# The MLP's token shift: TensorE transposes against on-chip transfers of whole rows

## The chip, the core and the metric

The kernel runs on one core of a Trainium2 chip. The core has TensorE (PE; matmuls and transposes, and PEld, its weight loads), VectorE (DVE), ScalarE (ACT), GpSimd (POOL) and SyncE (SP, which here issues DMAs only). The first four compute; each works through its own instructions in order, and semaphores order them among each other. The metric is the device time of one launch in microseconds.

## The reference

Sixteen sequences of 512 tokens with 128 channels go through a state-space layer and then through two layers of windowed attention, each with a gated MLP. `x` is fp32 throughout.

```python
def shift_token(t):
    t1, t2 = jnp.split(t, 2, axis=-1)
    t2 = jnp.pad(t2, ((0, 0), (1, 0), (0, 0)))[:, :-1]
    return jnp.concatenate([t1, t2], axis=-1)

def _layer(x, wqkv, qs, ksc, wo, lg, lb, w1, b1, w2, b2):
    h = shift_token(x)
    q, k, v = jnp.split(h @ wqkv, 3, axis=-1)
    ...                       # l2 norm, rotary, attention in windows of 64
    x = x + o @ wo
    h = shift_token(x)
    mu = h.mean(-1, keepdims=True)
    var = h.var(-1, keepdims=True)
    h = (h - mu) / jnp.sqrt(var + 1e-05) * lg + lb
    h = h @ w1 + b1
    a, g = jnp.split(h, 2, axis=-1)
    h = a * jax.nn.gelu(g, approximate=False)
    return x + h @ w2 + b2

x = x + _layernorm(ssd(_layernorm(x)))
x = x + _layernorm(two_layers(_layernorm(x)))
```

The token shift keeps the first 64 channels of a token and takes the other 64 from the token before it. It stands twice in a layer: before the projections, and before the MLP's LayerNorm. The change is about the second.

## The kernel before

A sequence lies in SBUF as 128 partitions of four blocks: token `128 m + p` is row `p`, block `m`. Two sequences (z = 0 and 1) are under way at a time. Three threads of steps are interleaved: attention (with the state-space layer between), MLP, and projections (qkv). The list `PASS` names the steps of one round over two sequences, 754 of them, with four MLPs: in thread order (1,1), (0,0), (1,0), (0,1), as (z, layer). `FIRST` fills the pipeline, `PASS` runs six times, `FINAL` empties it. `ORDER`, `FIRST_ORDER` and `FINAL_ORDER` are written out by hand as numbers of steps in these lists. Each engine runs over the whole order and takes the steps that are its own; so the order sets the sequence on every engine and on SP's queue, and semaphore counts set the waits.

The steps around the MLP's shift, with the lines of the profile:

- `wo_add` (DVE, L1123): adds the output projection to the residual, one block at a time, into `xres[z]` (SBUF).
- `x_turn` (PE, L625): four 128 x 128 transposes of `xres[z]` into the PSUM tile `pM`, half 0, so that channels lie on partitions. It waits for `wo_add` and for the MLP before (`resid`), which used `pM`.
- `x_lo` (ACT, L830, into `hM`) copies the 64 first channels out of `pM`; `x_hi` (DVE, L986) copies the other 64 one column later, which is the shift.
- `turn_h` (PE, L632): four transposes of `hM` back into `pM`, half 1, tokens on partitions again.
- `ln_stats` (DVE, L997, L1000), `ln_rstd` (POOL, L1197, L1198), `ln_apply` (DVE, L1011, four operations of 128 x 128): LayerNorm, from `pM` into `hn`. The same steps with kind "o" normalise the last output, from `xres` into `outb`, both in SBUF, twice a pass.
- `turn_hn` (PE, L637), `ln_affine` (ACT, L858), then `up_g`, `gelu`, `up_a`, `gate` in three chunks (L644, L866, L651, L1037), `down` (L657) and `resid` (L1042).
- `resid_bias` (POOL, L1226): residual plus bias. Its other wide operations are `rope_add` (L1233), `p_norm` (L1238) and `qk_scale` (L1247), 128 x 512 each.
- On SP: `v_shift` (L556) and `v_next` (L561) move 64 rows of 2 KB from `v_odd` to `v_even`, both in SBUF; `load` (L521) and `store` (L572) move sequences.

Of the kernel before, what the change touches and what calls it, by code (L numbers as in the profile page):

```python
# [99 lines left out]
def mlp_steps(z, layer):  # L100

    s = [(n, z, layer, 0) for n in ("x_turn", "x_lo", "x_hi", "resid_bias", "turn_h")]
    s += ln_steps(z, layer, "h")
    s += [(n, z, layer, 0) for n in ("turn_hn", "ln_affine")]
    s += [(n, z, layer, j) for j in range(CHUNKS) for n in ("up_g", "gelu", "up_a", "gate")]
    return s + [("down", z, layer, 0), ("resid", z, layer, 0)]
# [52 lines left out]
def ssd_done(first, z, again):  # L159
# [42 lines left out]
]  # L202
FIRST_ORDER = [
# [75 lines left out]
def build(nc, x, w_xproj, dt_bias, a_log, d_skip, wqkv, q_scale, k_scale, wo, ln_g, ln_b, w1, b1, w2, b2, const, out):  # L279
# [9 lines left out]
    with ctx:  # L289
# [105 lines left out]
        def semaphore(name):  # L395
            return ctx.enter_context(nc.semaphore(name))
# [897 lines left out]
```

## Time and profile before

| | us |
|---|---|
| median of 3 runs (1711.51 to 1712.63) | 1712.63 |
| the profiled execution | 1714.6 |
| its span, first to last instruction | 1712.8 |
| PE busy in the span | 1521.4 (89%) |
| DVE busy | 1181.7 (69%) |
| ACT busy | 1243.4 (73%) |
| POOL busy | 1184.3 (69%) |

The rows of the trace stand in a section of their own below. Busy time of PE counts matmuls whose ends are modelled; they are pipelined, so a matmul's recorded duration is longer than the slot that it takes in a dense stream. A group of the same line counts overlapping instructions once. Idle time before an instruction is named after what ended it. The chain is followed back from the last instruction, at each step to what released it or to the instruction before it on its engine. Durations of POOL are rough.

### The profile page before, as it was taken

The page shows a single profiled execution, that of the slowest core. Times are in us where ns is not written, and L with a number is a line of the kernel's source. Part 1 is how long each engine was busy: PE and PEld are TensorE (multiplying, and loading weights), DVE is VectorE, ACT ScalarE, POOL GpSimd, SP SyncE. Part 2 cuts the span into 40 slices and gives each one's busy share as a digit, 9 for nine tenths or more (in the row PEclk, how much of TensorE's full clock was granted, in tenths as well). Part 3 has the DMA queues.
Part 4 walks back from the last instruction along what each step waited for, and adds up shares of the span by engine and source line. Part 5 has one row for each costly group of instructions (what it writes and reads, how often), then busy time and mean ns, then how long its engine had stood idle before and what let it go on. Part 6 is the DMA issues. An engine that isn't in the chain of part 4 may idle for free.

```text
span 1712.8 us, 43467 instructions
## 1 busy us (share of the span) xinstructions
PE 1521.4 (89%) x14993; PEld 1034.6 (60%) x14993; DVE 1181.7 (69%) x3157; ACT 1243.4 (73%) x3735; POOL 1184.3 (69%) x1220
## 2 busy tenths in 40 slices
PE   3589998999989999899999999899998999989995
PEld 2257556665666666576656665666656656557563
DVE  3566876767776777767777677776767677765663
ACT  1267767977689677886778777797778867787782
POOL 1586777667777497666885677866877759755671
PEclk9999999999999999999999999999999999999998
DMA  3010101101110010100101001110011001010110
GB/s 117 19 23 18 29 20 33 24 17 23 29 33 17 23 33 20 32 17 20 29 20 38 17 20 26 35 24 23 20 30 35 13 21 33 20 29 14 23 29 13
DMA packets 41761, 45.27 MB, mean 26 GB/s; under 512 B 7586, under 2 KB 26572, under 8 KB 41548
## 3 DMA queue, kind: packets, MB, share of 16 engines
q1 hardware_dynamic: 41548, 42.49, 10.4%
q8 instruction: 126, 2.06, 0.5%
q14 instruction: 87, 0.71, 0.1%
HBM read 8.92 MB, written 4.19 MB: 8 GB/s over the span
## 4 chain that ended last, share of the span: by engine, by line
PE 66%; DVE 13%; ACT 9%; issue 8%; POOL 4%; DMA 0%; SPq 0%; DVEq 0%; PEldq 0%; PEld 0%; ACTq 0%; POOLq 0%
PE pQ L670 11%; PE pO L778 6%; PE pT L765 6%; PE pQ L678 5%; PE pS L758 5%; PE pO L785 5%; PE pM L657 5%; PE pM L644 5%; PE pM L651 4%; ACT probs L920 3%; DVE rs L1057 3%; PE pQ L696 2%; PE pS L748 2%; PE pQ L687 2%; DVE rot L1054 2%
## 5 line engine op out<-in xcount | busy, mean ns | idle before, releaser
L1233 POOL TENSOR_TENSOR rot<-rot,rs 128x512 f32<-128x512 f32 x256 | 324.3, 1270 | 148.2 <-DVE rs L1057 148.2
L1238 POOL TENSOR_TENSOR probs<-probs,rl 128x512 f32<-128x512 f32 x256 | 266.3, 1044 | 174.8 <-DVE rl L1114 174.8
L920 ACT ACTIVATE probs<-pS,nmx 128x128 f32<-128x128 f32 x1024 | 362.1, 377 | 30.9 <-DVE nmx L1109 29.8
L1247 POOL TENSOR_TENSOR rot<-rot,rnorm 128x512 f32<-128x512 f32 x256 | 264.0, 1043 | 78.2 <-ACT rnorm L878 74.4
L670 PE MATMUL pQ<-wqkv_s,hT 128*128 128x512 f32 x512 | 270.5, 625 | 15.7 <-ACT qT L830 8.5
L1054 DVE TENSOR_TENSOR rot<-pQ,tab_c 128x512 f32<-128x512 f32 x256 | 175.6, 686 | 84.1 <-ACT sq L872 83.0
L872 ACT ACTIVATE sq<-pQ 128x512 f32<-128x512 f32 x256 | 153.1, 602 | 98.1 <-PE pQ L670 95.2
L920 ACT ACTIVATION_READ_ACCUMULATOR probs<-pS,nmx 128x1 f32 x1024 | 222.3, 217 | 0.0
L1109 DVE TENSOR_REDUCE nmx<-pS 128x4 f32<-128x512 f32 x256 | 171.9, 683 | 59.4 <-PE pS L758 58.3
L1057 DVE TENSOR_TENSOR rs<-pQ,tab_s 128x256 f32<-128x256 f32 x512 | 190.9, 415 | 0.0
L830 ACT ACTIVATE probsT<-pT 128x512 f32<-128x512 f32 x256 | 154.0, 601 | 40.2 <-PE pT L765 38.7
L765 PE MATMUL pT<-cst,probs 128*128 128x128 f32 x1024 | 158.9, 278 | 8.4 <-ACT probsT L830 5.1
L765 PEld LDWEIGHTS pT<-cst,probs 128*128 128x128 f32 x1024 | 117.3, 141 | 76.5 <-issue 48.4
L1063 DVE TENSOR_REDUCE ss<-sq 128x16 f32<-128x1024 f32 x128 | 154.4, 1206 | 2.0 <-ACT rnorm L878 0.8
L778 PEld LDWEIGHTS pO<-probsT,v_even 128*64 128x64 f32 x2048 | 107.7, 137 | 75.9 <-issue 57.0
L785 PEld LDWEIGHTS pO<-wo_s,oT 128*128 128x128 f32 x1024 | 127.5, 191 | 38.7 <-ACT oT L830 26.3
L678 PE MATMUL pQ<-wqkv_s,hT 128*128 128x512 f32 x256 | 138.7, 624 | 13.0 <-DVE rs L1057 12.9
L778 PE MATMUL pO<-probsT,v_even 128*64 128x64 f32 x2048 | 132.5, 227 | 16.9 <-ACT probsT L830 13.8
L785 PE MATMUL pO<-wo_s,oT 128*128 128x128 f32 x1024 | 138.4, 278 | 5.7 <-ACT oT L830 4.8
L758 PE MATMUL pS<-kT,qT 64*64 64x128 f32 x4096 | 135.1, 270 | 0.0
L670 PEld LDWEIGHTS pQ<-wqkv_s,hT 128*128 128x128 f32 x512 | 82.9, 191 | 75.8 <-issue 67.0
L758 PEld LDWEIGHTS pS<-kT,qT 64*64 64x64 f32 x4096 | 122.7, 133 | 8.3 <-issue 0.2
(129 smaller groups left out, 3054.4 us busy)
## 6 DMA issues: line engine op xcount, KB each, us to landing
v_even<-v_odd SPq DMA_DIRECT2D x224, 128.0 KB, 2.2
xin<-in_L_attn_x_dram SPq DMA_DIRECT2D x17, 256.0 KB, 3.2
out_dram<-outb SPq DMA_DIRECT2D x16, 256.0 KB, 2.6
wqkv_s<-in_L_ffn_wqkv_dram SPq DMA_DIRECT2D x2, 768.0 KB
cst<-const_dram SPq DMA_DIRECT2D x1, 960.0 KB, 4.6
w_s<-in_L_ffn_w_dram SPq DMA_DIRECT2D x2, 341.0 KB
wo_s<-in_L_ffn_wo_dram SPq DMA_DIRECT2D x2, 256.0 KB
w_s<-in_L_ffn_w_dram SPq DMA_DIRECT2D x4, 64.0 KB
```

The lines of the kernel that those rows point to most:

```text
L670: mm(pQ[:, a, :], hT[:, m * P:(m + 1) * P], wqkv_s[:, layer, a * INNER:(a + 1) * INNER], start=True, stop=True).then_inc(s_proj, 1)
L678: mm(pQ[:, a, :], hT[:, m * P:(m + 1) * P], wqkv_s[:, layer, 2 * INNER:3 * INNER], start=True, stop=True).then_inc(s_proj_v, 1)
L758: last = mm(pS[a:a + WIN, g, h * P:(h + 1) * P], qT[z][r:r + DH, h, lo:lo + WIN], keys, start=False, stop=h == 3, skip_group_check=True)
L765: last = turn(pT[:, h * P:(h + 1) * P], probs[:, (n - 1) % 2, h, :], ident)
L778: last = mm(pO[g * DH:(g + 1) * DH, c * P + row:c * P + row + WIN], values[:, m, 2 * c + g, :], probsT[:, g, c, row:row + WIN], start=True ...
L785: last = mm(pO[:, 0:D], oT[:, c, :], wo_s[:, layer, c, :], start=c == 0, stop=c == 3)
L920: last = activation(probs[:, (n - 1) % 2, h, :], pS[:, (n - 1) % 2, h * P:(h + 1) * P], ACT.Exp, bias=nmx[:, (n - 1) % 2, h:h + 1], accum_ ...
L1054: v.tensor_tensor(c, x, tab_c[:, layer, m, a, :].unsqueeze(1).to_broadcast([P, HEADS, DH]), ALU.mult)
L1057: last = v.tensor_tensor(o[:, :, lo:lo + hf], x[:, :, other:other + hf], table, ALU.mult)
L1233: g.tensor_tensor(rot[:, slot, a, :], rot[:, slot, a, :], rs[:, slot, a, :], ALU.add).then_inc(s_rope_add, 1)
L1238: g.tensor_tensor(pair, pair, rl[:, (n - 1) % 2, :].unsqueeze(2).to_broadcast([P, 4, P]), ALU.mult).then_inc(s_p_norm, 1)
L1247: g.tensor_tensor(x, x, scale, ALU.mult).then_inc(s_qk_scale, 1)
```

## The change

The steps `x_turn`, `x_lo`, `x_hi` and `turn_h` go, with the tile `hM` and four semaphores. A step `h_shift` on SP takes their place: three DMAs within SBUF copy the rows of `xres[z]` to a second tile `moved[z]`, each one row further: 112 rows, the next 15, and the last row of blocks 0 to 2 to row 0 of blocks 1 to 3. It waits for the four `wo_add` and for the transfers of the step before it. `xres` and `moved` of a sequence become two halves of one tile `rows[z]`, so that a view of 2 x 64 elements (`token_rows`) holds the 64 first channels of a row of `xres` and the other 64 of the row of `moved`. `ln_stats` and `ln_apply` of the MLP read this view instead of `pM`; `ln_stats` waits for the 48 increments of the three transfers. `turn_hn` now waits for `resid` of the MLP before, which `x_turn` did. The three orders are laid anew: `PASS` has 742 steps instead of 754. No other step computes anything else.

```diff
-    s = [(n, z, layer, 0) for n in ("x_turn", "x_lo", "x_hi", "resid_bias", "turn_h")]
+    s = [(n, z, layer, 0) for n in ("h_shift", "resid_bias")]
...
 ORDER = [
-    321, 0, 426, 318, 427, 1, 428, 2, 429, 430, 5, 320, 433, 319, 3, 322, 4, 9, 6, 431, 434, 437, 432, 438, 14,
...
+    0, 319, 1, 414, 416, 415, 417, 2, 418, 5, 318, 3, 421, 422, 4, 9, 419, 320, 423, 425, 6, 14, 10, 7, 426,
...
-        xres = [sb(f"xres{z}", [P, BLK, D]) for z in range(2)]
+        rows = [sb(f"rows{z}", [P, 2 * BLK * D]) for z in range(2)]
+        xres = [r[:, 0:BLK * D].rearrange("p (m d) -> p m d", m=BLK) for r in rows]
+        moved = [r[:, BLK * D:2 * BLK * D].rearrange("p (m d) -> p m d", m=BLK) for r in rows]
...
-        hM = sb("hM", [P, T])
...
+                    elif name == "h_shift":
+
+                        sp.wait_ge(s_h_shift, 48 * count.nth("h_shift", n - 1))
+                        sp.wait_ge(s_wo_add, count.nth("wo_add", 4 * (n - 1 + count.first)))
+                        even = P - 16
+                        sp.dma_start(moved[z][1:even + 1, :, :], xres[z][0:even, :, :]).then_inc(s_h_shift, 16)
+                        sp.dma_start(moved[z][even + 1:P, :, :], xres[z][even:P - 1, :, :]).then_inc(s_h_shift, 16)
+                        sp.dma_start(moved[z][0:1, 1:BLK, :], xres[z][P - 1:P, 0:BLK - 1, :]).then_inc(s_h_shift, 16)
...
-                    elif name == "x_turn":
...
-                    elif name == "turn_h":
...
                     elif name == "turn_hn":
                         pe.wait_ge(s_ln_apply, count.so_far("ln_apply"))
+                        pe.wait_ge(s_resid, count.so_far("resid"))
...
-                    elif name == "x_lo":
...
-                    elif name == "x_hi":
...
+                def token_rows(z, kind, m):
+
+                    if kind == "o":
+                        return xres[z][:, m, :]
+                    own = rows[z][:, m * D:m * D + D // 2]
+                    return bass.AP(own.tensor, own.offset, [own.ap[0], [BLK * D + D // 2, 2], own.ap[1]])
+
...
-                            dve.wait_ge(s_turn_h, count.so_far("turn_h"))
+                            dve.wait_ge(s_h_shift, 48 * count.so_far("h_shift"))
...
-                            ins = v.bn_stats(stats[:, n % 2, m, :], src[:, m, :])
+                            ins = v.bn_stats(stats[:, n % 2, m, :], token_rows(z, kind, m))
...
-                            last = v.tensor_scalar(dst[:, m, :], src[:, m, :], mv[:, n % 2, m, 0:1],
+                            to = dst[:, m, :].rearrange("p (k f) -> p k f", k=2) if kind == "h" else dst[:, m, :]
+                            last = v.tensor_scalar(to, token_rows(z, kind, m), mv[:, n % 2, m, 0:1],
                                                    rstd[:, n % 2, m:m + 1], ALU.subtract, ALU.mult)
...
-            v.memset(hM[D // 2:D, 0:1], 0.0)
+            for z in range(2):
+                v.memset(moved[z][0:1, 0, :], 0.0)
```

## Rows read from the trace of the kernel before

**Rows 1.** Windows view, one pass: length, busy us (instructions) of PE PEld DVE ACT POOL, clock, DMA.

```profile
492.60:694.70 202.10, 187.27 (x1877) 127.96 (x1875) 146.85 (x392) 155.55 (x468) 148.08 (x153) 1.00 0.11 25
```

**Rows 2.** Page, part 4: shares of the chain that ended last, by engine.

```profile
PE 66%; DVE 13%; ACT 9%; issue 8%; POOL 4%; DMA 0%; SPq 0%; DVEq 0%; PEldq 0%; PEld 0%; ACTq 0%; POOLq 0%
```

**Rows 3.** Timeline of TensorE, 638 to 646 us: start, us, engine, line, operation, count.

```profile
643.44 0.61 PE L632 MATMUL pM<-cst,hM 128*128 128x128 f32 x4
643.88 0.60 PE L687 MATMUL pQ<-cst,rot 128*128 128x128 f32 x4
```

**Rows 4.** Groups by line and form: count, busy us, mean ns, idle before and releasers.

```profile
L625 PE MATMUL pM<-cst,xres 128*128 128x128 f32 x128 | 20.5, 284 | 3.2 <-DVE xres L1123 3.2
L632 PE MATMUL pM<-cst,hM 128*128 128x128 f32 x128 | 19.9, 278 | 12.5 <-ACT hM L830 10.9 <-issue 1.6
L986 DVE COPY hM<-pM 64x511 f32<-64x511 f32 x32 | 22.2, 694 | 2.4 <-PE pM L625 1.4
L997 DVE BATCH_NORM_STATS2 stats<-pM 128x6 f32<-128x128 f32 x128 | 28.5, 285 | 10.0 <-PE pM L632 9.7
L997 DVE BATCH_NORM_STATS2 stats<-xres 128x6 f32<-128x128 f32 x64 | 13.8, 278 | 0.1
L1011 DVE TENSOR_SCALAR hn<-pM,mv,rstd 128x128 f32<-128x128 f32 x128 | 43.6, 403 | 12.2 <-POOL rstd L1198 11.9
L1011 DVE TENSOR_SCALAR outb<-xres,mv,rstd 128x128 f32<-128x128 f32 x64 | 37.1, 640 | 5.3 <-POOL rstd L1198 5.3
```

**Rows 5.** Chain of waits in order of time, 492.6 to 694.7: start, us, what.

```profile
503.06 0.66 PE pM L632 x4
544.05 0.60 PE pM L625 x4
545.79 0.64 PE pM L632 x4
546.52 0.90 DVE stats L997 x4
578.56 0.69 DVE hM L986
585.29 1.04 DVE hn L1011 x3
```

**Rows 6.** Instructions of line 556 (SP), durations min/median/max ns, and time to landing.

```profile
L556 SPq DMA_DIRECT2D v_even<-v_odd x128: 461/462/1138, 64.5 to 1654.3; - x128
DMA to landing us min/median/max: 2.2/2.3/4.2
```

**Rows 7.** Timelines of VectorE and GpSimd around six LayerNorm steps (columns as in 3).

```profile
506.57 1.04 POOL L1238 TENSOR_TENSOR probs<-probs,rl 128x512 f32<-128x512 f32 x1
...
549.72 1.19 POOL L1238 TENSOR_TENSOR probs<-probs,rl 128x512 f32<-128x512 f32 x1
...
584.91 1.04 POOL L1247 TENSOR_TENSOR rot<-rot,rnorm 128x512 f32<-128x512 f32 x1
584.97 1.37 DVE L1011 TENSOR_SCALAR hn<-pM,mv,rstd 128x128 f32<-128x128 f32 x4 [0.93 <-POOL rstd L1198]
...
647.94 1.27 POOL L1233 TENSOR_TENSOR rot<-rot,rs 128x512 f32<-128x512 f32 x1
648.00 1.36 DVE L1011 TENSOR_SCALAR hn<-pM,mv,rstd 128x128 f32<-128x128 f32 x4 [0.93 <-POOL rstd L1198]
649.29 1.04 POOL L1247 TENSOR_TENSOR rot<-rot,rnorm 128x512 f32<-128x512 f32 x1
...
694.66 1.27 POOL L1233 TENSOR_TENSOR rot<-rot,rs 128x512 f32<-128x512 f32 x1
694.72 3.55 DVE L1011 TENSOR_SCALAR outb<-xres,mv,rstd 128x128 f32<-128x128 f32 x4 [0.64 <-POOL rstd L1198]
695.89 2.04 POOL L1247 TENSOR_TENSOR rot<-rot,rnorm 128x512 f32<-128x512 f32 x2
...
749.93 1.48 DVE L1011 TENSOR_SCALAR outb<-xres,mv,rstd 128x128 f32<-128x128 f32 x4
```

More of the change, by code:

```diff
@@ L441, in build @@
         s_tok_evac = semaphore("s_tok_evac")
-        s_turn_h = semaphore("s_turn_h")
         s_turn_hn = semaphore("s_turn_hn")
@@ L449, in build @@
         s_up_g = semaphore("s_up_g")
-        s_x_turn = semaphore("s_x_turn")
-        s_x_lo = semaphore("s_x_lo")
-        s_x_hi = semaphore("s_x_hi")
         s_turn_xn = semaphore("s_turn_xn")
@@ L455, in build @@
         s_v_next = semaphore("s_v_next")
+        s_h_shift = semaphore("s_h_shift")
         s_v_shift = semaphore("s_v_shift")
@@ L577, in section @@
                     sp.wait_ge(s_v_next, 16 * count.so_far("v_next"))
+                    sp.wait_ge(s_h_shift, 48 * count.so_far("h_shift"))
+                    sp.sem_inc(s_h_shift, 48 * count.rest("h_shift"))
                     sp.sem_inc(s_v_shift, 16 * count.rest("v_shift"))
@@ L619, in section @@
                         last.then_inc(s_turn_x, 1)
-                    elif name == "x_turn":
-                        pe.wait_ge(s_wo_add, count.nth("wo_add", 4 * (n - 1 + count.first)))
-                        pe.wait_ge(s_resid, count.so_far("resid"))
-                        for m in range(BLK):
-                            last = turn(pM[:, 0, m * P:(m + 1) * P], xres[z][:, m, :], ident)
-                        last.then_inc(s_x_turn, 1)
-                    elif name == "turn_h":
-                        pe.wait_ge(s_x_lo, count.so_far("x_lo"))
-                        pe.wait_ge(s_x_hi, count.so_far("x_hi"))
-                        pe.wait_ge(s_gate, count.so_far("gate"))
-                        for m in range(BLK):
-                            last = turn(pM[:, 1, m * P:(m + 1) * P], hM[:, m * P:(m + 1) * P], ident)
-                        last.then_inc(s_turn_h, 1)
                     elif name == "turn_hn":
                         pe.wait_ge(s_ln_apply, count.so_far("ln_apply"))
+                        pe.wait_ge(s_resid, count.so_far("resid"))
                         for m in range(BLK):
@@ L790, in section @@
                     pe.sem_inc(s_turn_x, count.rest("turn_x"))
-                    pe.sem_inc(s_turn_h, count.rest("turn_h"))
                     pe.sem_inc(s_turn_hn, count.rest("turn_hn"))
@@ L794, in section @@
                     pe.sem_inc(s_up_a, count.rest("up_a"))
-                    pe.sem_inc(s_x_turn, count.rest("x_turn"))
                     pe.sem_inc(s_down, count.rest("down"))
@@ L852, in section @@
                         copy(hT[0:D // 2, :], pQ[0:D // 2, 0, :]).then_inc(s_shift_lo, 1)
-                    elif name == "x_lo":
-                        act.wait_ge(s_x_turn, count.so_far("x_turn"))
-                        copy(hM[0:D // 2, :], pM[0:D // 2, 0, :]).then_inc(s_x_lo, 1)
                     elif name == "ln_affine":
@@ L936, in section @@
                     act.sem_inc(s_shift_lo, count.rest("shift_lo"))
-                    act.sem_inc(s_x_lo, count.rest("x_lo"))
                     act.sem_inc(s_ln_affine, count.rest("ln_affine"))
@@ L973, in link @@
                     dve.wait_ge(s_dve_chain, count.next_link())
-                def halves(a):
-                    return a.rearrange("p (a h f) -> p a h f", a=2, h=HEADS)
+                def token_rows(z, kind, m):
[3 more added lines that the diff above has]
+                    return bass.AP(own.tensor, own.offset, [own.ap[0], [BLK * D + D // 2, 2], own.ap[1]])
                 for name, z, layer, arg, n in count.steps():
@@ L983, in section @@
                                       pQ[D // 2:D, 0, 0:T - 1]).then_inc(s_shift_hi, 1)
-                    elif name == "x_hi":
-                        dve.wait_ge(s_x_turn, count.so_far("x_turn"))
-                        v.tensor_copy(hM[D // 2:D, 1:T],
-                                      pM[D // 2:D, 0, 0:T - 1]).then_inc(s_x_hi, 1)
                     elif name == "ln_stats":
@@ L991, in section @@
                         if kind == "h":
-                            dve.wait_ge(s_turn_h, count.so_far("turn_h"))
+                            dve.wait_ge(s_h_shift, 48 * count.so_far("h_shift"))
                         if kind == "o":
                             dve.wait_ge(s_resid, count.so_far("resid"))
-                        src = {"h": pM[:, 1, :].rearrange("p (m d) -> p m d", m=BLK), "o": xres[z]}[kind]
                         for m in range(BLK):
-                            ins = v.bn_stats(stats[:, n % 2, m, :], src[:, m, :])
+                            ins = v.bn_stats(stats[:, n % 2, m, :], token_rows(z, kind, m))
                         link(ins)
@@ L1007, in section @@
                             dve.wait_ge(s_stored[z], (count.section + (n == 8)) * 16)
-                        src = {"h": pM[:, 1, :].rearrange("p (m d) -> p m d", m=BLK), "o": xres[z]}[kind]
                         dst = {"h": hn, "o": outb[z]}[kind]
                         for m in range(BLK):
-                            last = v.tensor_scalar(dst[:, m, :], src[:, m, :], mv[:, n % 2, m, 0:1],
+                            to = dst[:, m, :].rearrange("p (k f) -> p k f", k=2) if kind == "h" else dst[:, m, :]
+                            last = v.tensor_scalar(to, token_rows(z, kind, m), mv[:, n % 2, m, 0:1],
                                                    rstd[:, n % 2, m:m + 1], ALU.subtract, ALU.mult)
@@ L1128, in section @@
                     dve.sem_inc(s_shift_hi, count.rest("shift_hi"))
-                    dve.sem_inc(s_x_hi, count.rest("x_hi"))
                     dve.sem_inc(s_ln_stats, count.rest("ln_stats"))
```

207 rows, old and new, of tables (FINAL_ORDER, FIRST_ORDER, ORDER) are left out of this document.

## The prediction

> **What bounds the kernel now.** I read the windows of whole passes first, then the chain of waits, then the groups by line and shape, and last the timelines around the steps that change. The six middle passes are alike; the one from 492.6 us takes 202.1 us, and in it TensorE is busy 187.3 us (92.7%), ACT 155.5, POOL 148.1, DVE 146.9, at the full granted clock [rows 1]. Two thirds of the chain are TensorE's, DVE has 13%, ACT 9%, POOL 4%, DMA nothing [rows 2]. The reader should see in [rows 3] that the shift's transposes lie in a packed stream: four of them are recorded as 0.61 us, but the next matmul begins 0.44 us after the first (643.44 to 643.88). So the steady pass is bound by TensorE's in-order stream, with 14.8 us of gaps in it, and by the short dependencies through DVE and POOL that end some of these gaps.
>
> A pass has four MLPs and the program 32, so what I work out for a pass counts eight times for the program.
>
> **Removed from TensorE.** `x_turn` and `turn_h`, four transposes each: 64 groups. They are busy 20.5 + 19.9 = 40.4 us, and TensorE idles 3.2 + 12.5 = 15.7 us just before them, mostly for the copy of the first turn's result [rows 4]: upper end 56 us. The packed slots alone are 64 x 0.44 = 28 us [rows 3]. The lower end is what the chain of a steady pass holds of them, 0.66 + 0.60 + 0.64 = 1.9 us [rows 5], 15 us for the program. I take the 28 us and half of the idle time, 8 us: **-36 us**. The slots count in full because the stream around them is packed; the idle time by half because the instruction behind often waits for something else as well.
>
> **Removed from DVE and ACT.** `x_hi` is 694 ns x 32 = 22.2 us of DVE [rows 4]. One of the four stands in the chain of a pass, with 0.69 us [rows 5]: **-5.5 us** (ends 0 and -22). `x_lo` runs on ACT, and what it holds up is the idle time that is already counted; nothing more for it.
>
> **Added: three transfers on SP's queue.** Each issue holds SP 0.46 us, and a transfer of 64 rows of 2 KB between the same kind of tiles lands 2.2 to 2.3 us after its issue began, 4.2 at most [rows 6]. The third issue begins 0.92 us after the first, so the rows are there 3.1 to 5.1 us after the last `wo_add`; I take 3.3, near the median. Today's shortest way from the start of `x_turn` to `ln_stats` is 2.5 us (544.05 to 546.52 [rows 5]). In the old list 19 steps lie between the last `wo_add` and this `ln_stats`, and 26 to 33 in the other three MLPs; in the new list it is 20 to 23 steps everywhere. At 202.1 us for 742 steps that is 5 to 6 us, and 3 us at the density of the 2.5 us case. So only the first MLP of layer 0 has a longer way, by about 0.8 us, part of which the list has laid between. Behind a late `ln_stats` stand `rope`, `p_rl` and `smax` on DVE, and for these wait POOL's `rope_add` and ACT's exponentials. Ends: below nothing by 1 us a pass for the three shorter ways (-8 us), and +1.3 us a pass at the worst landing of one MLP (+10 us); I take **0**. On SP four times 1.39 us of issues are added; behind `h_shift` stand `v_shift`, `v_next`, `store` and `load`, and a `v_shift` comes at most these 1.4 us late, which `pv` sees only where it is next. Cover: the five steps and more that the new list lays between `h_shift` and the next SP step.
>
> **Changed: where LayerNorm reads.** `ln_stats` costs the same from either memory, 285 ns from pM, 278 from xres [rows 4]. `ln_apply` does not. From pM four of them take 1.37 us, with a wide POOL operation running from 584.91 beside them [rows 7]. The same operation from xres, in the output's LayerNorm, took 3.55 us beside three wide POOL operations that fill 694.66 to 697.93; the fourth ended 0.34 us after the last of these. Where only the end of one POOL operation was in the way the four took 1.48 us (749.93) [rows 7]. The means show it too: 403 ns from pM, 640 from xres [rows 4]. By these rows the change puts the MLP's `ln_apply` on the dear side, and what POOL does at its four places sets the price. At 584.97 a chain of wide operations is ready, and in the new list `qk_scale` and `rope_add` stand directly behind `ln_rstd`: 3.55 - 1.37 = 2.2 us. At 648.00 there are two, at 647.94 and 649.29: about 1.4, two thirds of it. At the other two places the wide operation in the way ends at 550.91 and 507.61, little after `ln_apply` begins: 1.48 - 1.37 = 0.1 each [rows 7]. Sum 3.8 us a pass, 30 us of DVE time, more than `x_hi` gives back. On the path I put only the first, because there the chain runs through `hn` (1.04 us of it [rows 5]) into the next `rope`: 2.2 x 8 = **+18 us** (ends 0, and 70, which is 2.2 at each of the 32).
>
> A rule of the Trainium skill speaks against the change here. Advanced Engine Details and Errata, VectorE Performance Modes, says that a one-source VectorE operation runs in a two-port mode when source and destination lie in SBUF with even outermost counts, and that the second port is shared with GpSimd, so that the two block each other. The trace agrees with the blocking (3.55 us against 1.37). The new source is a view of 2 x 64 elements, whose outermost count is even; by the rule it pays like xres and the +18 us stand; without it the term would be nothing.
>
> That the split view behaves like xres no row shows, so the other way is a rival below.
>
> **The new order.** No row shows it. TensorE's gaps are 14.8 us a pass [rows 1]; an order that closes or opens 2 us of them moves the time by 16 us either way. I take 0 and keep both ends.
>
> **Sum.** -36 - 5.5 + 0 + 18 + 0 = -23.5 us. The profiled execution took 1714.6 us with a span of 1712.8; the median of the runs is 1712.63, practically the span. 1712.6 - 23.5 = **1689 us**, and with the order's 16 us either way 1673 to 1705.
>
> **Rivals.** First, the split view doesn't block: `ln_apply` costs what it does from pM, and the time is 1712.6 - 41.5 = 1671 us, down to 1651 if all 56 us come back. For it: the view differs in form from the only blocked row. Against it: memory and operation are the same. 18%.
>
> Second, slower: `ln_apply` becomes the wait that takes the place of the turns. DVE stands in its four operations behind POOL's wide ones, and `rope`, `smax` and `p_rl` queue behind them. It decides from the point at which the price on the path exceeds what is saved, 41.5/32 = 1.3 us per MLP; with 1.5 to 2.2 at each MLP the time is 1719 to 1741. For it: POOL is busy 73% of a pass, and a new list can put wide operations at all four places. Against: at two of the four only the end of one is in the way now. 17%, and 3% for other ways to be slower, such as SP's queue standing behind a late `wo_add`.
>
> Third, the change does not do what it says: the freed slots become gaps, since each MLP still goes through the same DVE and POOL steps, and the transfers merely take the place of the turns. Then the lower end of TensorE's term counts: -15 - 5.5 + 18 = -2.5, 1710 us. 12%.
>
> **How the numbers follow.** Forecast 50%: 1689. 0.2% of the time is 3.4 us, about what a measurement of this kernel can tell from no change. Faster is the forecast and the first rival, 0.68; same the third, 0.12; slower the second and the 3%, 0.20. For 8 in 10 the range leaves out the far half of the first rival and the dearer part of the second: 1662 to 1722.
>
> **What would show it.** A steady pass of the changed kernel should take 199 us (2.9 less, 23.5/8), with TensorE busy 182 us of it (40.4/8 = 5 less). `hn`'s operations should have a mean of 500 to 650 ns instead of 403, the longest over 1 us beside wide POOL operations; `ln_stats` should wait under 1 us each for transfers that land 2.2 to 2.6 us after their issue. `hn` at 340 ns throughout would prove the first rival; a pass in which TensorE's gaps exceed 20 us (14.8 + 5) behind a longer `hn` the second; TensorE 5 us less busy in an unchanged pass the third. The prediction is wrong outright if the transfers land later than 5 us after `wo_add`, or if the new list moves TensorE's gaps by more than 2 us a pass at places that have nothing to do with the shift.

## The result, and the profile after

The changed kernel takes 1729.79 us (median; 1727.93 to 1733.77) against 1712.63: a ratio of 1.0101, 95% interval 1.0088 to 1.0114. It is 17 us slower, and outside the range that was given. The profiled execution took 1727.93 us, with a span of 1726.1.

Windows of the kernel after: a steady pass, and the last section from the end of the last steady pass on (columns as in [rows 1]).

```profile
488.50:691.50 203.00, 183.73 (x1845) 124.75 (x1844) 148.56 (x389) 154.30 (x463) 147.36 (x153) 1.00 0.12 30
...
1506.20:1726.10 219.90, 176.52 (x1780) 116.62 (x1778) 123.05 (x304) 141.80 (x431) 107.73 (x106) 0.93 0.11 26
```

A steady pass took 202.1 us before, with TensorE busy 187.3 [rows 1]. TensorE did lose work, 3.5 us of it, but its gaps grew from 14.8 to 19.3 us, so the pass is 0.9 us longer (1.0 to 2.1 in the four behind it, against 202.1). The last section took 209.3 us before, with TensorE busy 175.0: it is 10.6 us longer. The first section is 4.3 us shorter. So of the 13.3 us between the two profiled executions the last section alone holds 10.6, where the prediction counted the program as eight equal passes. The page's chain shares, each engine's part of the chain that ended last, are after:

```profile
PE 57%; DVE 15%; POOL 12%; issue 8%; ACT 6%; DMA 2%; SPq 1%; PEldq 0%; PEld 0%; DVEq 0%; POOLq 0%; ACTq 0%
```

TensorE held 66% of the chain before, POOL 4%, and transfers nothing [rows 2]. The groups by line and form that answer to [rows 4] are first those of after (the MLP's `ln_stats` and `ln_apply` on DVE, then `turn_hn` and the transposes of the attention's probabilities on TensorE), then the last two as they were before:

```profile
L985 DVE BATCH_NORM_STATS2 stats<-rows 128x6 f32<-128x128 f32 x192 | 41.4, 278 | 8.6 <-DMA rows<-rows 8.1
L999 DVE TENSOR_SCALAR hn<-rows,mv,rstd 128x128 f32<-128x128 f32 x128 | 69.3, 602 | 12.2 <-POOL rstd L1186 12.1
L631 PE MATMUL pM<-cst,hn 128*128 128x128 f32 x128 | 21.8, 295 | 37.7 <-DVE hn L999 37.6
L759 PE MATMUL pT<-cst,probs 128*128 128x128 f32 x1024 | 160.6, 280 | 21.9 <-POOL probs L1226 19.7 <-ACT probsT L822 1.3
```

```profile
L637 PE MATMUL pM<-cst,hn 128*128 128x128 f32 x128 | 20.6, 285 | 7.9 <-DVE hn L1011 7.8
L765 PE MATMUL pT<-cst,probs 128*128 128x128 f32 x1024 | 158.9, 278 | 8.4 <-ACT probsT L830 5.1 <-POOL probs L1238 2.9
```

`hn` went from 403 to 602 ns, 43.6 to 69.3 us busy [rows 4]. `turn_hn` waited 7.8 us for `hn` before and 37.6 after, the transposes of the probabilities 2.9 us for POOL before and 19.7 after. Only the first of these two waits belongs to `ln_apply`: with `ln_apply` reading PSUM again (e2 below) the first falls to 14.8 us, while the second stays at 16.8. Timelines of POOL, DVE and TensorE after, around one MLP's `ln_apply` (start, us, engine, line):

```profile
580.41 1.04 POOL L1235 TENSOR_TENSOR rot<-rot,rnorm 128x512 f32<-128x512 f32 x1
581.41 1.26 POOL L1221 TENSOR_TENSOR rot<-rot,rs 128x512 f32<-128x512 f32 x1
...
580.47 2.80 DVE L999 TENSOR_SCALAR hn<-rows,mv,rstd 128x128 f32<-128x128 f32 x4 [0.93 <-POOL rstd L1186]
583.30 0.69 DVE L1042 TENSOR_TENSOR rot<-pQ,tab_c 128x512 f32<-128x512 f32 x1
...
583.33 0.66 PE L631 MATMUL pM<-cst,hn 128*128 128x128 f32 x4 [1.56 <-DVE hn L999]
```

Two wide POOL operations run from 580.41 to 582.67; the four operations on `hn` begin 0.06 us after the first and end 0.60 us after the second. Behind them `rope` starts at 583.30 on DVE, and TensorE has stood for 1.56 us. At the four MLPs of most passes the four operations take 1.11, 2.80, 2.92 and 2.39 us, against 1.36 to 1.37 everywhere before.

### The profile page after: what moved, and what is told of

Read it like the earlier page. It is cut to its first block, busy times and chain, and to the rows that moved or that the text cites. A ratio compares the mean times of both kernels' runs of the same rounds, so it can differ in the third digit from the quotient of the medians.

```text
span 1726.1 us, 42986 instructions
## 1 busy us (share of the span) xinstructions
PE 1498.8 (87%) x14737; PEld 1009.4 (58%) x14737; DVE 1193.1 (69%) x3126; ACT 1232.3 (71%) x3703; POOL 1182.4 (69%) x1220
## 4 chain that ended last, share of the span: by engine, by line
PE 57%; DVE 15%; POOL 12%; issue 8%; ACT 6%; DMA 2%; SPq 1%; PEldq 0%; PEld 0%; DVEq 0%; POOLq 0%; ACTq 0%
PE pQ L664 9%; PE pO L772 5%; PE pO L779 5%; PE pT L759 5%; PE pS L752 5%; PE pM L638 4%; PE pM L651 4%; PE pM L645 4%; PE pQ L672 4%; POOL probs L1226 3%; DVE rs L1045 3%; DVE hn L999 2%; PE pQ L690 2%; PE pS L742 2%; PE pQ L681 2%
## 5 line engine op out<-in xcount | busy, mean ns | idle before, releaser
L759 PE MATMUL pT<-cst,probs 128*128 128x128 f32 x1024 | 160.6, 280 | 21.9 <-POOL probs L1226 19.7
```

Of the source, the lines that this page charges most:

```text
L759: last = turn(pT[:, h * P:(h + 1) * P], probs[:, (n - 1) % 2, h, :], ident)
```

## The experiments

Three explanations were tested against each other: the blocked `ln_apply` (the lock), the transfers, and the removed work on TensorE that didn't show. The orders run through all three, since the change comes with new ones. In the expectations of e1 to e4, e7 and e11, theory A is the lock, B the new order and C the transfers; e6 takes its theory A from e5, and the other expectations say themselves what their letters stand for. Every ratio is against the kernel before, run again beside the experiment; the interval in brackets is the 95% one.

**The lock, taken away and put in alone.** In e2 `ln_apply` reads PSUM again, in the changed kernel.

```diff
-                            to = dst[:, m, :].rearrange("p (k f) -> p k f", k=2) if kind == "h" else dst[:, m, :]
-                            last = v.tensor_scalar(to, token_rows(z, kind, m), mv[:, n % 2, m, 0:1],
+                            src = pM[:, 1, m * P:(m + 1) * P] if kind == "h" else xres[z][:, m, :]
+                            last = v.tensor_scalar(dst[:, m, :], src, mv[:, n % 2, m, 0:1],
```

> The changed kernel, but the MLP's ln_apply reads pM (old contents of its second half) instead of the rows; ln_stats still reads the rows and waits for the transfers. This leaves the shifted values out of the result. Theory A: hn's four operations take 1.37 us everywhere, TensorE's waits for hn fall from 37.6 us to the 8 us of before, and the time to about 1700 us (1729.8 - 30). Theory B: the waits go but the time stays above 1720. Theory C: above 1720.

Measured: 1707.49 us, ratio 0.9967 [0.9954, 0.998], short of the 1700 that I had expected. In e4 the kernel before, in its own order, reads SBUF instead, and nothing else changes.

```diff
-                        src = {"h": pM[:, 1, :].rearrange("p (m d) -> p m d", m=BLK), "o": xres[z]}[kind]
+                        src = xres[z]
```

> The kernel before with one edit: the MLP's ln_apply reads xres in SBUF instead of pM; all turns and copies stay. This leaves the shift out of LayerNorm's second half. Theory A: hn's operations get the price of 2.2, 1.4, 0.1 and 0.1 us a pass at least, TensorE waits for hn, and the time rises by 18 to 30 us, to 1731 to 1742. Theories B and C: under 1720.

Measured: 1755.38 us, ratio 1.0243 [1.0223, 1.0262], 13 us above the upper end that I had expected. So the lock costs 1729.8 - 1707.5 = 22 us in the changed kernel and 42 us alone in the old one (1712.98 for the kernel before in that set of runs). Groups by form of e2 (first two lines) and of e4 (last two), each kernel's `hn` and `turn_hn`:

```profile
L999 DVE TENSOR_SCALAR hn<-pM,mv,rstd 128x128 f32<-128x128 f32 x128 | 43.6, 403 | 12.2 <-POOL rstd L1187 12.1
L631 PE MATMUL pM<-cst,hn 128*128 128x128 f32 x128 | 20.9, 287 | 15.5 <-DVE hn L999 14.8
```

```profile
L1011 DVE TENSOR_SCALAR hn<-xres,mv,rstd 128x128 f32<-128x128 f32 x128 | 76.9, 660 | 12.2 <-POOL rstd L1198 12.1
L637 PE MATMUL pM<-cst,hn 128*128 128x128 f32 x128 | 23.6, 312 | 34.3 <-DVE hn L1011 34.3
```

TensorE's wait for `hn` goes with the price: 37.6 us after, 14.8 without the lock, 22.8 between them, where the medians differ by 22.3. The two profiled executions that the waits come from differ by 18.7 us, so the match is not to the microsecond; 7.1 of the 18.7 lie in the last section (219.9 against 212.8). In e4 the wait grows by 26.5 us (7.8 to 34.3) and the time by 42. For the rest there are two candidates, the delay of `rope` and `smax` behind `hn` on DVE, and the granted clock, whose mean was 0.979 in e4 against 0.992 before; they were not separated.

**What the lock is.** My first theory was that only the one-source form is blocked, and that a form with two SBUF sources would be free of it. e5 (old order) and e6 (new order) use one:

```diff
-                            to = dst[:, m, :].rearrange("p (k f) -> p k f", k=2) if kind == "h" else dst[:, m, :]
-                            last = v.tensor_scalar(to, token_rows(z, kind, m), mv[:, n % 2, m, 0:1],
+                            if kind == "h":
+                                to = dst[:, m, :].rearrange("p (k f) -> p k f", k=2)
+                                by = rstd[:, n % 2, m:m + 1].unsqueeze(2).to_broadcast([P, 2, D // 2])
+                                last = v.scalar_tensor_tensor(to, token_rows(z, kind, m), mv[:, n % 2, m, 0:1], by,
+                                                              ALU.subtract, ALU.mult)
...
```

> The changed kernel with the orders of the kernel before (as e1_old_order), and the MLP's ln_apply as scalar_tensor_tensor, whose second input is the reciprocal deviation broadcast along the row. Theory A (the price comes from the form of the operation, which waits for POOL's wide operations): four of them take about 1.4 us at all four places, and the time falls from 1759 to 1715 or less. If the old order then also turns the freed TensorE slots into time it is 1680 to 1700; if the path goes through LayerNorm's steps anyway, 1705 to 1715. Rival (any read of SBUF by ln_apply pays): 1750 or more.

> The changed kernel with its own orders and ln_apply as scalar_tensor_tensor. Theory A: as the PSUM reading one, 1705 to 1712, now with the right values. Rival (any read of SBUF pays): 1725 to 1735.

Measured: 1774.5 us (1.0358 [1.0337, 1.0378]) and 1733.32 us (1.0118 [1.0099, 1.0137]): no gain, the theory was wrong. The four operations of e6 take 1.14, 2.93, 2.99 and 2.51 us, as in after. The timeline of DVE in e6, beside two wide POOL operations that fill 581.80 to 584.11:

```profile
581.86 2.93 DVE L1001 SCALAR_TENSOR_TENSOR hn<-rows,mv,rstd 128x128 f32<-128x128 f32 x4 [0.93 <-POOL rstd L1191]
```

e5 is even 15 us slower than the one-source form in the same order (e1 below, 1759.04); its operations on `hn` are only 0.1 to 0.2 us dearer at each place, its mean granted clock is 0.967 against 0.976, and the cause is open. e9 keeps the two-source form and takes the factor from PSUM, so that only one source is in SBUF; a copy of 128 x 4 brings it there.

```diff
+                            link(v.tensor_copy(pM[:, 1, 0:BLK], rstd[:, n % 2, :]))
...
+                                by = pM[:, 1, m:m + 1].unsqueeze(2).to_broadcast([P, 2, D // 2])
```

> The changed kernel with its own orders; ln_apply of the MLP is scalar_tensor_tensor with its first input from the rows (SBUF) and its second, the reciprocal deviation, from PSUM: one operation of 128 x 4 copies it to the free half of pM first. Theory A, mended (what waits for POOL is an operation that reads or writes SBUF by both ports, be it one input in the fast form or two inputs): four operations take about 1.4 us, TensorE's waits for hn fall to about 15 us, the time is 1706 to 1713. Rival (any ln_apply with the rows in SBUF pays): 1728 or more.

Measured: 1707.3 us, ratio 0.9971 [0.9956, 0.9986], 0.3% faster than the kernel before and 22 us faster than after. Timelines of e9, POOL and DVE, at the place shown for after:

```profile
579.47 1.04 POOL L1242 TENSOR_TENSOR rot<-rot,rnorm 128x512 f32<-128x512 f32 x1
580.47 1.27 POOL L1228 TENSOR_TENSOR rot<-rot,rs 128x512 f32<-128x512 f32 x1
...
579.52 0.17 DVE L998 COPY pM<-rstd 128x4 f32<-128x4 f32 x1 [0.93 <-POOL rstd L1193]
579.73 1.12 DVE L1003 SCALAR_TENSOR_TENSOR hn<-rows,mv,pM 128x128 f32<-128x128 f32 x4
```

The same two POOL operations fill 579.47 to 581.74, and the four operations run through beside them in 1.12 us. The same rows of the shift tile are read as in after, so neither the split view nor SBUF as such is the cause. This is what the Trainium skill says (SBUF — State Buffer, Who interferes with whom): an operation of VectorE with two SBUF inputs contends with a GpSimd operation that reads SBUF, one with a single SBUF input outside the two-port modes doesn't. e6 and e9 agree with it (2.93 us and 1.12).

**The transfers.** In e3 LayerNorm reads the rows of `xres` and does not wait for the transfers; they are still issued, and `resid` waits for them, which is late enough: no DVE wait for them is left in its trace. In e7 (on e2) `h_shift` issues nothing.

```diff
+                    return xres[z][:, m, :].rearrange("p (k f) -> p k f", k=2)
...
-                            dve.wait_ge(s_h_shift, 48 * count.so_far("h_shift"))
+                            k = sum(s[0] == "h_shift" for s in count.listed[:count.at])
+                            dve.wait_ge(s_wo_add, count.nth("wo_add", 4 * (k - 1 + count.first)))
...
+                        dve.wait_ge(s_h_shift, 48 * count.so_far("h_shift"))
```

> The changed kernel, but LayerNorm reads xres alone, so ln_stats waits for wo_add and not for the transfers; they are still issued, and resid waits for them instead. This leaves the shift out of the result. Theory C: the time falls by 8 us (the idle time that ended with the transfers) or more, to 1722 or less. Theories A and B: 1725 to 1730.

```diff
-                        sp.dma_start(moved[z][1:even + 1, :, :], xres[z][0:even, :, :]).then_inc(s_h_shift, 16)
...
+                        sp.sem_inc(s_h_shift, 48)
```

> The changed kernel with its own orders, ln_apply reading pM (as e2_psum_apply) and no transfers: h_shift waits for wo_add and raises its semaphore at once. This leaves the shift out of the result. Theory C (the transfers hold something up): 1695 or less, well under the 1707.5 of e2_psum_apply. Theories A and B: within 4 us of it.

Measured: e3 1725.1 us (1.0066 [1.0049, 1.0084]), 4.7 less than after; e7 1703.2 us (0.9942 [0.992, 0.9964]), 4.3 less than e2. So the transfers cost 4 to 5 us. e3, which takes away the wait alone, gains as much on after as e7, which takes the transfers as well, gains on e2; so what they cost seems to lie in the wait for them (8.1 us of DVE's idle time, the row above). Both differences are small: by the intervals the first is clear of no change, the second is at the edge. The transfer rows of after (one tile's instructions; durations min/median/max ns):

```profile
L571 SPq DMA_DIRECT2D rows<-rows x32: 541/542/607, 133.2 to 1695.8; - x32
L572 SPq DMA_DIRECT2D rows<-rows x32: 839/860/1438, 133.8 to 1696.4; - x32
L573 SPq DMA_DIRECT2D rows<-rows x32: 540/542/1700, 134.8 to 1697.3; - x32
```

**The orders.** e1 is the change in the old orders, e12 the same without the lock, e11 the kernel before in the new ones, and e8 is e6 with the old final order alone. The lists of numbers are named in the cuts below and not printed.

```diff
-ORDER, FIRST_ORDER, FINAL_ORDER of after
+ORDER, FIRST_ORDER, FINAL_ORDER of before, h_shift where x_turn was, without x_lo, x_hi, turn_h
```

> The changed kernel with the orders of the kernel before: h_shift stands where x_turn stood, x_lo, x_hi and turn_h are struck out, nothing else is moved. Theory A (ln_apply from SBUF stands behind POOL's wide operations and TensorE waits for hn): the price is paid in any order, so 1720 us or more. Theory B (the newly laid order is the worse one; its last section alone is 10.6 us longer): the freed TensorE slots show and the time is under 1712, about 1700. Theory C (the transfers arrive late or hold up SP): as A, 1720 or more.

> The changed kernel in the old orders, ln_apply reading pM (the shift's values are left out). The step that sized TensorE's freed slots says 1712.6 - 28 to 36 = 1677 to 1685. The differences so far (old order, price alone: +42; with the change as well: +46) say that the slots bring nothing in the old order: 1710 to 1718.

```diff
-ORDER, FIRST_ORDER, FINAL_ORDER of before
+ORDER, FIRST_ORDER, FINAL_ORDER of after, x_turn, x_lo, x_hi where h_shift is, turn_h ahead of ln_stats
```

> The kernel before in the new orders: x_turn, x_lo and x_hi stand where h_shift stands, turn_h directly before ln_stats. If the new orders are worse in themselves (theory B): 1720 or more. If they are as good: 1705 to 1718; then the change without the price gains only what e2_psum_apply shows against this.

```diff
-FINAL_ORDER of after
+FINAL_ORDER of before, h_shift where x_turn was, without x_lo, x_hi, turn_h
```

> As e6_two_input_new_order, but the last section has the old order (x_turn's place for h_shift). If the newly laid last order is what costs 3.6 us there even without the price (212.8 against 209.2 us in e2_psum_apply), this is 3 to 4 us faster than e6_two_input_new_order; if it is TensorE's lower granted clock at the end (0.961 against 0.965), no faster.

Measured: e1 1759.04 (1.0266 [1.024, 1.0292]), e12 1733.26 (1.0132 [1.0103, 1.0161]), e11 1796.43 (1.0492 [1.0477, 1.0508]), e8 1738.0 (1.0142 [1.0126, 1.0158]). Each order is bad for the other kernel: the old one costs the changed kernel 26 us without the lock (e12 - e2) and 29 with it (e1 - after), the new one costs the kernel before 84. e8 is 4.7 us slower than e6, not 3 to 4 faster, so the old final order does not help the changed kernel. Both of my figures for e12 were below what came. One row of e12, in the view of groups, shows a possible reason: DVE's `ln_stats` now waits four times as long for the transfers as in the new order.

```profile
L986 DVE BATCH_NORM_STATS2 stats<-rows 128x6 f32<-128x128 f32 x192 | 41.7, 279 | 32.5 <-DMA rows<-rows 32.2
```

So the effect of "the order" cannot be told apart from that of the steps by exchanging orders.

**The slots on TensorE.** e10 is the changed kernel with eight transposes more per MLP, put ahead of the wait for `hn`.

```diff
+                        pe.wait_ge(s_resid, count.so_far("resid"))
+                        for m in range(2 * BLK):
+                            turn(pM[:, 0, (m % BLK) * P:(m % BLK + 1) * P], ident, ident)
                         pe.wait_ge(s_ln_apply, count.so_far("ln_apply"))
-                        pe.wait_ge(s_resid, count.so_far("resid"))
                         for m in range(BLK):
```

> The changed kernel with eight transposes of the identity put in per MLP, on TensorE before its wait for hn: the work that the change removed, where TensorE waits anyway. If TensorE's slots are what bounds this kernel, 8 x 0.055 to 0.11 us x 32 come back, 1744 to 1758. If these gaps are set by LayerNorm on DVE and POOL, under 1735; and if the missing work costs granted clock, no more than 1730.

Measured: 1731.39 us (1.0107 [1.009, 1.0124]). All 28 us of transposes back (256 x 0.11), 1.6 us more than after, which is no difference by the intervals: there, TensorE had nothing else to do. But that place lies in front of the lock's wait. The last three runs ask it of the stream itself. e13 is the kernel before with one transpose in place of four in `x_turn` and in `turn_h`, all waits and copies kept; e14 is e9, and e15 the kernel before, with 256 more transposes ahead of every second `turn_q`.

```diff
-                        for m in range(BLK):
+                        for m in range(1):
                             last = turn(pM[:, 0, m * P:(m + 1) * P], xres[z][:, m, :], ident)
...
-                        for m in range(BLK):
+                        for m in range(1):
                             last = turn(pM[:, 1, m * P:(m + 1) * P], hM[:, m * P:(m + 1) * P], ident)
...
```

> The kernel before with its own orders; x_turn and turn_h transpose one block instead of four each (the shift of the other three blocks is left out, so the output is not the reference's). Nothing else changes: the same waits, copies and steps. It measures the term on which the prediction failed: 32 x 2 x 3 slots of 0.11 us, 21.1 us of TensorE's packed stream, go. Theory A (a slot taken from TensorE's stream shows in the time, and the new order gave it back): 1712 - 21 = 1691 us or less, a steady pass near 199.5 us with gaps as before, 14.8 us. Theory B (the slots become gaps, since each MLP still goes through its DVE, ACT and POOL steps, and a thinner stream is granted the lower clock more often): 1705 to 1715 us, gaps of 16.5 to 17.5 us in a steady pass.

```diff
+                        if m % 2 == 0:
+                            for c in range(4):
+                                turn(pQ[:, 0, c * P:(c + 1) * P], ident, ident)
```

> e9_psum_factor (the change without the lock) with the slots that the change took from TensorE put back at another place: 256 transposes in 64 groups of four, ahead of every second turn_q, in the projections. Nothing else changes, and the result is unchanged. Theory A (slots count in full): 1707 + 28 = 1735 us, a steady pass 3.5 us longer. Theory B (the slots had become gaps): at most 1712 us, a steady pass within 1 us of the 200.0 to 201.7 of e9_psum_factor, with gaps 3 us shorter and fewer stretches at the lower clock.

> The kernel before with the same 256 transposes ahead of every second turn_q. It tells whether TensorE's stream has a price for more slots even where it has none for fewer. Theory A (slots count in full): 1712 + 28 = 1740 us. Theory B (they go into the gaps): 1712 to 1718 us, gaps of 11.5 to 12.5 us in a steady pass. Price up but not down (B in e13_short_turns and A here) would mean that the old order had its dependencies and TensorE's stream balanced, so that both set the end at once.

Measured: e13 1714.08 us, ratio 0.9999 [0.9974, 1.0024]; e14 1716.02 us (1.0016 [1.0007, 1.0026]), 8.7 more than e9; e15 1726.55 us (1.008 [1.0063, 1.0097]), 13.7 more than before. Neither theory had e14 or e15: both times lie between the two. A steady pass of e13, e15 and e9, in the windows view of each:

```profile
490.50:692.70 202.20, 185.30 (x1853) 125.48 (x1852) 147.06 (x392) 155.72 (x468) 148.06 (x153) 1.00 0.11 25
```

```profile
494.40:698.00 203.60, 190.00 (x1908) 131.51 (x1907) 146.46 (x393) 155.86 (x469) 148.23 (x153) 1.00 0.11 25
```

```profile
1290.00:1490.00 200.00, 183.50 (x1844) 124.78 (x1843) 144.16 (x393) 154.12 (x463) 147.86 (x153) 1.00 0.12 31
```

In e13 TensorE is busy 2.0 us less than in [rows 1] and the pass is 0.1 us longer, at the full granted clock: the gaps took all of it, 16.9 us instead of 14.8. Over the span TensorE is busy 1506.0 us instead of 1521.4, 15.4 less, and its gaps are 13.4 longer. They grew in front of steps that have nothing to do with the shift. Groups of before, then of e13 (`proj`, `proj_v` and `turn_q`; the last field is the idle time before them and what ended it):

```profile
L670 PE MATMUL pQ<-wqkv_s,hT 128*128 128x512 f32 x512 | 270.5, 625 | 15.7 <-ACT qT L830 8.5 <-ACT hT L830 3.7 <-issue 2.7
L678 PE MATMUL pQ<-wqkv_s,hT 128*128 128x512 f32 x256 | 138.7, 624 | 13.0 <-DVE rs L1057 12.9
L687 PE MATMUL pQ<-cst,rot 128*128 128x128 f32 x512 | 79.3, 278 | 11.2 <-ACT v_odd L830 8.8 <-issue 1.3 <-POOL rot L1247 0.5
```

```profile
L670 PE MATMUL pQ<-wqkv_s,hT 128*128 128x512 f32 x512 | 270.6, 625 | 17.7 <-ACT qT L830 8.0 <-ACT hT L830 5.9 <-issue 2.7
L678 PE MATMUL pQ<-wqkv_s,hT 128*128 128x512 f32 x256 | 139.9, 629 | 15.9 <-DVE rs L1057 15.8
L687 PE MATMUL pQ<-cst,rot 128*128 128x128 f32 x512 | 79.2, 277 | 13.8 <-ACT v_odd L830 10.8 <-issue 1.3 <-POOL rot L1248 1.2
```

TensorE comes to these steps earlier and waits 2.0, 2.9 and 2.6 us longer for ACT and DVE. In e15 the other direction is not free: 2.7 us more busy in a pass, 1.2 us of it out of the gaps, 1.5 us in the time. A slot that is added costs between a third and a half of itself (8.7 of 28 us in e14, 13.7 in e15). Slots that are removed are worth nothing that can be measured: by the interval of e13 at most about 4.5 of the 21 us. This holds for the order as it stands; an order laid anew for the shorter stream of e13 was not run.

## Why the prediction was wrong, point by point

**TensorE's slots, -36 us: the step that failed.** It said that the slots count in full because the stream around them is packed. The stream is packed in stretches, and TensorE did lose 3.5 us a pass, what 8 x 0.44 gives. But at the end of each stretch stands a wait for DVE, ACT or POOL, and the slots went into these waits: e13 takes 21 us of slots out of the kernel before and gains nothing. Even the lower end, 15 us, is more than e7 gains from slots, idle time, `x_hi` and order together, 9 us. The 8 us of idle time in the term were not tested by themselves: e13 keeps the copies and the waits for them. A row that could have warned was the share of TensorE in the chain, 66% [rows 2], where TensorE is busy 89% of the span: not all of its busy time sets the end.

**`x_hi`, -5.5 us, and the order, 0 with 16 us either way.** Neither can be measured by itself. With the lock and the transfers gone (e7), everything that is left of the change, slots, `x_hi`, `x_lo` and the order together, gains 1712.4 - 1703.2 = 9 us, where the first two terms alone were put at 41.5. For the order the exchanges show differences of 26 to 84 us, so its ends of 16 us had no ground. What the new order does by itself stays open.

**Transfers, 0 with ends -8 and +10.** Measured +4 to +5 us, within the ends. The size of an issue was off: 0.54, 0.86 and 0.54 us, not 0.46 each, so the third begins about 1.4 us after the first instead of 0.92. `ln_stats` waited for them 7 times, up to 2.0 us, where I had expected under 1 us.

**The lock, +18 us.** The mechanism was right, and so was its price at each place. The prices of 3.55, about 2.8, 1.48 and 1.48 us for the four places of the old order came out in e4 as 3.54, 2.92, 1.45 and 1.23. For DVE I had 30 us; the group went up by 25.7. What failed is the sentence that put only one place on the path. In the new order the places take 1.11, 2.80, 2.92 and 2.39 us, and TensorE stands before `turn_hn` at the last three of them, about 1.6, 0.8 to 1.7 and 0.8 us in most passes, where e2 shows at most 0.12 there: +22 us, within the ends 0 and 70. That 18 lies so near to 22 is luck in part: one place at 2.2 us a pass was forecast, three places at 1.0 to 1.6 came.

**The rivals.** The second one, at 17%, has the direction and the mechanism, and its 1719 to 1741 us holds the time. Its point of decision, 1.3 us per MLP, was too high: against 1.37 the four places differ by -0.26, +1.43, +1.55 and +1.02 us, 0.9 in the mean, and the kernel is slower nonetheless, because the 41.5 us against which it was set were not there. The third rival, that the freed slots become gaps, is right as well (12%). I had put the two as alternatives; they hold together, and their sum was on no line of mine. With e7 as base the sum now is -9 + 4 + 22 = +17 us. That it meets the measured difference is no check of the parts: before, e7, e2 and after stand one behind the other, and the three terms are the differences between neighbours, so they add up whatever the causes are.

**The signs that were named.** `hn` at 500 to 650 ns: 602. Gaps over 20 us a pass behind a longer `hn`, as the sign of the second rival: 19.0 to 20.3. A pass of 199 us with TensorE busy 182: 203 to 204, and 183.6 to 185.2. Landings of 2.2 to 2.6 us after the issue: medians of 2.5, 2.2 and 1.7 for the three transfers, 3.6 at most. Gaps moved by more than 2 us a pass at places that have nothing to do with the shift: the wait of the probabilities' transposes, the largest such move, grew by 13.5 us in the whole program, 1.7 a pass; others, of up to 6.7 us, go both ways.

## What to carry to other kernels

Count work that is taken out of the busiest engine only at the price that its place in the chain of waits has, and test that price by cutting the work short without touching its waits: here 21 us of slots (15 us of recorded busy time) of an engine that is busy for 93% of a pass were worth nothing. When an operand moves from PSUM to SBUF, look at what POOL runs beside the instruction; if one of two operands can stay in PSUM, the move can be had without the lock, as in e9. Work that is saved and waits that are new do not have to be alternatives, so a rival may be the sum of two.

## What the runs showed of the hardware

An operation with two SBUF sources on DVE stood behind POOL like the one-source form (2.93 against 2.80 us for four), and with one source in PSUM it didn't (1.12 us); I had not expected the first.

An issue of a transfer within SBUF held SP's queue 0.86 us for 15 rows and 0.54 us for 112 rows or for one, in the rows above; the reason is not settled.

The granted clock fell while TensorE stood. Windows of after, ahead of and in a low stretch of the last section, the transposes in it, and a window of before:

```profile
1690.00:1700.00 10.00, 5.21 (x65) 4.69 (x64) 3.76 (x15) 0.83 (x2) 1.26 (x2) 1.00 0.09 26
1700.00:1710.30 10.30, 5.29 (x9) 2.50 (x10) 4.33 (x14) 1.46 (x2) 2.67 (x3) 0.50 0.09 25
```

```profile
1704.15 1.11 PE L631 MATMUL pM<-cst,hn 128*128 128x128 f32 x4 [8.73 <-DVE hn L999]
```

```profile
1687.80:1698.00 10.20, 7.19 (x11) 3.12 (x12) 2.80 (x7) 2.02 (x3) 0.52 (x1) 0.50 0.10 27
```

In after TensorE stood for `hn` from 1695.42 to 1704.15. From 1700.0 on the clock was 0.50 (1.2 GHz instead of 2.4), and the four transposes behind the wait took 1.11 us instead of the 0.66 shown at 583.33. The kernel before has a low stretch of the same length there, and it began within a shorter wait, of 4.47 us until 1689.94; so this stretch is not what the change brought. But the last section of after has two more low stretches, 10.2 us from 1522.5 and 6.8 us from 1614.7, and its mean granted clock is 0.93, against 0.96 before. How much of the last section's 10.6 us that is, no run separates.
